# A graph network's edge pass with its gate network stacked in pairs, comparison numbers in PSUM, and the first sums inside the one-hot stage

## The diff under test

The comparison numbers 0 to 127 are copied into PSUM, and the one-hot comparisons of the key stage, the edge pass and `tally` read them there in place of SBUF. The gate network takes two columns of edges at a time: transposes of 80 columns, and weights laid out twice on a block diagonal. TensorE does the sum of chunk n-2 at the end of a step, ScalarE does table, transposed attributes and activation of chunk n-1 in the step of chunk n, the message tile is doubled, and VectorE evicts the sums one step later. The scans, copies and the start of the first normalisation move into the one-hot stage, one piece per iteration, all on VectorE.

```diff
 # key stage
+        numbers = turned[:, 0:P]
+            ch.step(v.tensor_copy(numbers, k.iota[:]))
-                    v.tensor_tensor(hot[b][0], bc(blk[0][:, here], NT), rows_of(k.iota[:, 0:NT], C), ALU.is_equal)
+                    v.tensor_tensor(hot[b][0], bc(blk[0][:, here], NT), rows_of(numbers[:, 0:NT], C), ALU.is_equal)
...
-                    v.tensor_tensor(lane_hot[b], bc(loc[1][:, here], P), rows_of(k.iota[:], HC), ALU.is_equal)
+                    v.tensor_tensor(lane_hot[b], bc(loc[1][:, here], P), rows_of(numbers, HC), ALU.is_equal)
...
 # edge pass
-        val3 = ph.sb("val3", [P, COL, 3, RW], BF16)
+        val3 = [ph.sb(f"val3{b}", [P, COL, 3, RW], BF16) for b in two]
-        w1, w2, b1 = ph.sb("w1", [RBF, F]), ph.sb("w2", [F + 1, F]), ph.sb("b1", [F, 1])
+        w1, w2, b1 = ph.sb("w1", [2 * RBF, 2 * F]), ph.sb("w2", [2 * F + 1, 2 * F]), ph.sb("b1", [2 * F, 1])
+        numbers = ph.ps("numbers", [P, 512])[:, 0:P]
...
 # TensorE, in this order within a step
-                        for c in range(GR):
-                            ins = nc.tensor.transpose(ps_t[0:RBF, u, c * P:(c + 1) * P], attr[p][:, u, c * RBF:(c + 1) * RBF], k.ident[:])
+                        for c in range(PAIR):
+                            ins = nc.tensor.transpose(ps_t[0:2 * RBF, u * PAIR + c, :], attr[p][:, u, c * 2 * RBF:(c + 1) * 2 * RBF], k.ident[:])
...
-                            ins = mm(ps_2[:, (u * GR + c) * F:(u * GR + c + 1) * F], act1[0:F + 1, u, c * P:(c + 1) * P], w2[:], start=True, stop=True)
+                    for c in range(CHR * PAIR):
+                        ins = mm(ps_2[:, c * 2 * F:(c + 1) * 2 * F], act1[:, c, :], w2[:], start=True, stop=True)
...
-                        ins = mm(ps_1[0:F, u, :], w1[:], eT[:, u, :], start=True, stop=True)
-                    ins.then_inc(s_1, 1)
+                    mm(ps_1[0:2 * F].rearrange("p c g -> p (c g)"), w1[:], eT[:].rearrange("p c g -> p (c g)"), start=True, stop=True).then_inc(s_1, 1)
+                if live(n, 2):
+                    pe.wait_ge(s_val, n - 1)
...
 # VectorE
+                if live(n, 3):
+                    dve.wait_ge(s_seg, n - 2)
+                    v.tensor_reduce(k.parts[:, bass.ds((n - 3) * (CHR * RW), CHR * RW)].rearrange("p (u w) -> p u w", u=CHR),
...
-                    ch.step(v.tensor_tensor(hot_s8[o], bc(r[:, :, SL], P), rows_of(k.iota[:], COL), ALU.is_equal, saturate=False))
+                    ch.step(v.tensor_tensor(hot_s8[o], bc(r[:, :, SL], P), rows_of(numbers, COL), ALU.is_equal, saturate=False))
...
 # one-hot stage, VectorE, once per iteration n of 114
+                if n < WIDTH:
+                    ch.step(v.tensor_tensor_scan(parts[:, :, n], k.keep_u[:], parts[:, :, n], 0.0, ALU.mult, ALU.add))
+                elif n < WIDTH + NT:
+                    ch.wait()
+                    at = dve.value_load(k.erow[0:1, n - WIDTH:n - WIDTH + 1], min_val=0, max_val=NS - 1)
+                    ch.step(v.tensor_copy(k.agg[:, n - WIDTH, 0:WIDTH], k.parts[:, bass.ds(at * WIDTH, WIDTH)]))
...
+            norm.dve(dve, ch, t1[:], k.h[:], gain[:], bias[:])
...
 # tally
-                    ins = v.tensor_tensor(hot[b][:, u * GR:(u + 1) * GR, :], bc(k.dloc[:, bass.ds(n * (EX * GR) + u * GR, GR)], P), rows_of(k.iota[:], GR), ALU.is_equal)
+                    ins = v.tensor_tensor(hot[b][:, u * GR:(u + 1) * GR, :], bc(k.dloc[:, bass.ds(n * (EX * GR) + u * GR, GR)], P), rows_of(lanes[:], GR), ALU.is_equal)
```

More of the change, by code:

```diff
@@ L494, in _ @@
                     here = bass.ds((t * 2 + b) * C, C)
-                    v.tensor_tensor(hot[b][0], bc(blk[0][:, here], NT), rows_of(k.iota[:, 0:NT], C), ALU.is_equal)
-                    v.tensor_tensor(hot[b][1], bc(blk[1][:, here], NT), rows_of(k.iota[:, 0:NT], C), ALU.is_equal).then_inc(s_hot[b], 1)
+                    v.tensor_tensor(hot[b][0], bc(blk[0][:, here], NT), rows_of(numbers[:, 0:NT], C), ALU.is_equal)
+                    v.tensor_tensor(hot[b][1], bc(blk[1][:, here], NT), rows_of(numbers[:, 0:NT], C), ALU.is_equal).then_inc(s_hot[b], 1)
                 for b in range(2):
@@ L630, in _ @@
                     here = bass.ds((t * 2 + b) * HC, HC)
-                    v.tensor_tensor(lane_hot[b], bc(loc[1][:, here], P), rows_of(k.iota[:], HC), ALU.is_equal)
-                    v.tensor_tensor(block_hot[b], bc(blk[1][:, here], NT), rows_of(k.iota[:, 0:NT], HC), ALU.is_equal).then_inc(s_lanes[b], 1)
+                    v.tensor_tensor(lane_hot[b], bc(loc[1][:, here], P), rows_of(numbers, HC), ALU.is_equal)
+                    v.tensor_tensor(block_hot[b], bc(blk[1][:, here], NT), rows_of(numbers[:, 0:NT], HC), ALU.is_equal).then_inc(s_lanes[b], 1)
                 for b in range(2):
@@ L986, in edge_pass @@
         turn, wgt = ph.sb("turn", [P, COL]), ph.sb("wgt", [P, COL])
-        w1, w2, b1 = ph.sb("w1", [RBF, F]), ph.sb("w2", [F + 1, F]), ph.sb("b1", [F, 1])
+        w1, w2, b1 = ph.sb("w1", [2 * RBF, 2 * F]), ph.sb("w2", [2 * F + 1, 2 * F]), ph.sb("b1", [2 * F, 1])
         half = ph.sb("half", [P, 1])
-        eT, act1 = ph.sb("eT", [RBF, CHR, W]), ph.sb("act1", [64, CHR, W])
-        ps_t, ps_1 = ph.ps("ps_t", [P, CHR, 512]), ph.ps("ps_1", [P, CHR, 512])
+        PAIR = GR // 2
+        eT, act1 = ph.sb("eT", [2 * RBF, CHR * PAIR, P]), ph.sb("act1", [2 * F + 1, CHR * PAIR, P])
+        ps_t, ps_1 = ph.ps("ps_t", [P, CHR * PAIR, P]), ph.ps("ps_1", [P, CHR * PAIR, P])
+        numbers = ph.ps("numbers", [P, 512])[:, 0:P]
         ps_2, ps_s = (ph.ps(n, [P, 512]) for n in ("ps_2", "ps_s"))
@@ L1036, in _ @@
             sp.wait_ge(s_ones, 1)
[L1037 to L1040, removed]
+            for q in two:
+                f = slice(q * F, (q + 1) * F)
+                sp.dma_start(w1[q * RBF:(q + 1) * RBF, f], i["L0_gnn_F1W"]).then_inc(s_w, 16)
+                sp.dma_start(w2[f, f], i["L0_gnn_F2W"]).then_inc(s_w, 16)
+                sp.dma_start(w2[2 * F:2 * F + 1, f], i["L0_gnn_F2b"].rearrange("(a n) -> a n", a=1)).then_inc(s_w, 16)
+                sp.dma_start(b1[f, :], column(i["L0_gnn_F1b"])).then_inc(s_w, 16)
             def step(n, s, t):
@@ L1078, in _ @@
             mm = nc.tensor.matmul
-            pe.wait_ge(s_w, 64)
+            pe.wait_ge(s_w, 128)
             def step(n, s, t):
@@ L1102, in step @@
                     pe.sem_inc(s_pe_turn, 1)
-                    for u in range(CHR):
-                        for c in range(GR):
-                            ins = mm(ps_2[:, (u * GR + c) * F:(u * GR + c + 1) * F], act1[0:F + 1, u, c * P:(c + 1) * P], w2[:], start=True, stop=True)
+                    for c in range(CHR * PAIR):
+                        ins = mm(ps_2[:, c * 2 * F:(c + 1) * 2 * F], act1[:, c, :], w2[:], start=True, stop=True)
                     ins.then_inc(s_2, 1)
@@ L1118, in step @@
                     pe.sem_inc(s_pe_turn, 1)
+                    mm(ps_1[0:2 * F].rearrange("p c g -> p (c g)"), w1[:], eT[:].rearrange("p c g -> p (c g)"), start=True, stop=True).then_inc(s_1, 1)
+                if live(n, 2):
+                    pe.wait_ge(s_val, n - 1)
+                    after(pe, s_ev, n - 2)
+                    pe.sem_inc(s_pe_turn, 1)
                     for u in range(CHR):
-                        ins = mm(ps_1[0:F, u, :], w1[:], eT[:, u, :], start=True, stop=True)
-                    ins.then_inc(s_1, 1)
+                        for c in range(GR):
+                            ins = mm(ps_s[:, u * (3 * RW):(u + 1) * (3 * RW)], hot_s8[p][:, u * GR + c, :], val3[p][:, u * GR + c].rearrange("p j w -> p (j w)"),
+                                     start=(c == 0), stop=(c == GR - 1))
+                    ins.then_inc(s_seg, 1)
             steps(pe, step, 2)
@@ L1127, in _ @@
             a = nc.scalar.activation
-            act.wait_ge(s_w, 64)
+            act.wait_ge(s_w, 128)
             def step(n, s, t):
                 p, b = s % 2, s
-                st = n * CHR
+                if live(n, 1):
+                    act.wait_ge(s_dl, n)
+                    act.sem_inc(s_taken, 1)
+                    after(act, s_exp, n - 2)
+                    for u in range(CHR):
+                        block_i = act.value_load(k.irow[0:1, bass.ds((n - 1) * CHR + u, 1)], min_val=0, max_val=NT - 1)
+                        ins = a(table[1 - p][:, u], k.emb3[:, :, bass.ds(block_i * G, G)], ACT.Copy)
+                    ins.then_inc(s_table, 1)
+                    act.wait_ge(s_t, n)
+                    a(eT[:], ps_t[0:2 * RBF], ACT.Copy).then_inc(s_tc, 1)
+                if live(n, 2):
+                    act.wait_ge(s_2, n - 1)
+                    a(gate[p][:], ps_2[:, 0:COL * F].rearrange("p (c f) -> p c f", f=F), ACT.Copy).then_inc(s_2c, 1)
                 if live(n, 0):
@@ L1135, in step @@
                     after(act, s_kept[p], halves(s, t) * 32)
+                    after(act, s_t, n - 1)
                     a(wt[p][:], rows[b][:, :, WT], ACT.Copy)
@@ L1138, in step @@
```

(71 more changed lines are left out.)

## What the kernel has to compute

```python
gate = silu(edge_attr @ F1W + F1b) @ F2W + F2b            # 40 -> 48 -> 48 per edge
gate = gate + (emb[atom_z[src]] * (emb[atom_z[dst]] @ adapt)).sum(-1, keepdims=True)
cw = where(d < 6, 0.5 * (cos(pi * d / 6) + 1), 0)
mj = node_mult[dst]
msg = gate * h[dst] * (cw * mj)[:, None]
agg = segment_sum(msg, src); tot = clip(segment_sum(mj, src), 1e-8)
h = layernorm(h + agg / tot[:, None], gn, bn)
for i in range(4): ...       # attention layers over the same edges
# then: an MLP stage, a weighted sum stage, a plain sum stage
```

## Where the time went without the edit

| | before |
|---|---|
| median of 3 runs | 16660.92 us (16614.99 to 16723.33) |
| profiled execution | 16637.34 us, span 16635.7 us |
| PE / PEld busy | 58% / 46% |
| VectorE (DVE) busy | 67% |
| ScalarE (ACT) busy | 32% |
| GpSimd (POOL) busy | 56% |
| key stage, gathers | 123.8 to 2461.3 us |
| edge pass, transposes | 2486.4 to 5247.0 us |
| one-hot stage, comparisons | 5292.1 to 5881.3 us |

### One profiled run, no edit

How to read it: one execution, slowest core, us unless ns; L and a number is a source line. 1 busy time by engine, 2 the same in 40 slices (tenths; PEclk the granted TensorE clock), 3 DMA queues, 4 the chain that set the end, 5 groups by cost and what they waited for, 6 DMA issues and landing times. The chain is left out here.

```text
span 16635.7 us, 392824 instructions
## 1 busy us (share of the span) xinstructions
PE 9596.0 (58%) x115995; PEld 7636.4 (46%) x115995; DVE 11221.7 (67%) x27173; ACT 5368.0 (32%) x15471; POOL 9241.3 (56%) x11101
## 2 busy tenths in 40 slices
PE   2011008888885338975896599569926666543332
PEld 1011005444543037864885588468824444343332
DVE  6985006666665567985897599759954455369788
ACT  0000003333331015652663266336613433322222
POOL 7888777666665714431442244124427777637365
PEclk9855555555555569988997799789967878775765
DMA  3522335555556237644663566266622222262532
GB/s 109 176 71 80 98 101 102 102 102 103 102 101 69 53 108 215 175 127 173 181 174 89 203 174 175 64 234 175 174 58 62 62 66 63 49 201 71 144 112 54
DMA packets 1458570, 1976.56 MB, mean 119 GB/s; under 512 B 411908, under 2 KB 1125764, under 8 KB 1451465
## 3 DMA queue, kind: packets, MB, share of 16 engines
q1 hardware_dynamic: 1074622, 1326.66, 25.5%
q0 software_dynamic: 309216, 511.82, 18.0%
q10 hardware_dynamic: 74552, 135.95, 2.5%
HBM read 1245.74 MB, written 614.07 MB: 112 GB/s over the span
## 5 line engine op out<-in xcount | busy, mean ns | idle before, releaser
L681 POOL DMA_INDIRECT attend_rows<-key_rows,attend_fetch_now x1824 | 1749.2, 959 | 2060.2 <-PE attend_seg L1717 1732.5
L1761 ACT ACTIVATE attend_hot<-attend_lane_hot,attend_share 128x128 f32<-128x128 fp8e4 x7296 | 2228.6, 388 | 1244.6 <-DVE attend_share L1784 1213.4
L681 POOL DMA_INDIRECT edges_rows<-raw,edges_perm_now x1824 | 1866.6, 1023 | 883.9 <-issue 782.1
L681 POOL DMA_INDIRECT keys_rows<-table,keys_staged x1564 | 1848.4, 1182 | 470.7 <-issue 470.7
L1717 PE MATMUL attend_seg<-attend_rows,attend_hot 128*128 128x49 f32 x14592 | 1821.2, 279 | 126.2 <-ACT parts_layer L1765 83.5
L1717 PEld LDWEIGHTS attend_seg<-attend_rows,attend_hot 128*128 128x128 f32 x14592 | 1738.9, 196 | 211.8 <-issue 209.5
L681 POOL DMA_INDIRECT mlp_xin<-table,mlp_staged x1564 | 1510.4, 966 | 473.1 <-issue 472.5
L1088 PE MATMUL edges_ps_t<-ident,edges_attr 128*40 128x128 f32 x1824 | 427.8, 413 | 1433.7 <-ACT edges_attr L1137 1433.7
L681 POOL DMA_INDIRECT tally_rows<-rows_by_source,tally_origin_now x912 | 977.6, 1072 | 299.7 <-issue 234.0
L1704 PE MATMUL attend_qx<-attend_table,attend_oht 128*128 128x90 bf16 x21888 | 1098.5, 208 | 67.2 <-DMA attend_oht<-src_hots 65.0
L1801 DVE TENSOR_REDUCE attend_mraw<-attend_top 128x2 f32<-128x1024 f32 x912 | 1110.4, 1218 | 16.2 <-PE attend_top L1737 12.4
(11 more groups left out here) (543 smaller groups left out, 23436.7 us busy)
## 6 DMA issues: line engine op xcount, KB each, us to landing
key_rows<-expand_out SPq DMA_DIRECT2D x304, 624.0 KB
attend_ea<-edge_attrs SPq DMA_DIRECT2D x912, 160.0 KB
attend_table<-q SPq DMA_DIRECT2D x1832, 67.5 KB
expand_oht<-dst_hots SPq DMA_DIRECT2D x304, 384.0 KB, 3.9
attend_oht<-src_hots SPq DMA_DIRECT2D x912, 128.0 KB
attend_lane_hot<-src_hots_by_edge SPq DMA_DIRECT2D x912, 128.0 KB
raw<-keys_rows ACTq DMA_DIRECT2D x46, 2176.0 KB
rows_by_source<-spread_out SPq DMA_DIRECT2D x152, 576.0 KB, 4.8
```

Of the source, the lines that this page charges most:

```text
L681: return nc.gpsimd.indirect_dma_start(out=out, out_offset=None, in_=table, in_offset=bass.IndirectOffsetOnAxis(ap=index, axis=0))
L1761: ins = nc.scalar.activation(hot[p][:, u, c, :], lane_hot8[r][:, u, c, :], ACT.Copy, scale=share[p][:, u, c:c + 1])
```

## Expected

The prediction took a round of waits between TensorE, ScalarE and VectorE to bound the edge pass, and gathers to pace the key and one-hot stages. It summed 330 + 200 + 65 = 595 us to 16065 us, range 15890 to 16320 us.

## Timing with the edit

New time over old: 0.9619, so faster.

The changed kernel took 16029.29 us (median of 4 runs, 15984.29 to 16058.83) against 16651.91 us for the kernel before; the ratio of the means is 0.9619, with a 95% interval of 0.9579 to 0.9659. The profiled execution had a span of 16037.2 us, 598.5 us under the span before.

A forecast was written before the change was run, and what follows sets the result against it.

The forecast's parts named there:

- Key stage, forecast 200 us: Key stage: gathers slowed while comparisons run return to 1.25 us each with numbers in PSUM, 150 + 53 us, about 200 us.
- Edge pass, forecast 330 us: Edge pass: most of TensorE's wait goes and GpSimd sets the pace, 1.45 us saved on each of 228 chunks, 330 us.
- Tally, forecast zero: Both tallies: reading the comparison numbers from PSUM was counted as a gain of zero.
- One-hot stage, forecast 65 us: One-hot stage: 50.1 us of scans fit VectorE's idle time, about 15 us of copies and turnover go too, 65 us.

## Looking back

### Why the prediction was right in sum, and where it was wrong in parts

The forecast was 16065 us, in a range of 15890 to 16320 us, and the kernel took 16029.29 us.

**The main cause.** The change made 3.81% (ratio 0.9619) from two parts of similar size. Comparison numbers in PSUM, alone on the kernel before, gave the ratio 0.9807: 16345.51 against 16670.41 us, 325 us. They hardly speed VectorE up (the key stage's comparison of 128x2176 takes 2.41 us instead of 2.42); they stop it from holding GpSimd's gathers where those set the pace. All the rest of the change, with the numbers left in SBUF, gave the ratio 0.985: 16407.7 us, 263 us. Most of that is the edge pass, whose round of waits got shorter than its gathers: from its first to its last gather it took 2746.9 us before, 2571.7 us with the numbers in SBUF and 2487.6 us with both parts. Merging the first sums into the one-hot stage adds about 57 us.

**Key stage, forecast 200 us, measured 199.2 us.** The step was to compare the gathers started in a stretch with comparisons (185 in 381 us) with what 1.25 us each would give. After the change 306 gathers started in the same stretch. With the numbers put back into SBUF the stage took 2337.6 us again, so the cause is shown. The gathers that started under these comparisons took 199.1 us more than 0.944 us each before, and 0.1 us more after. All gathers of the stage together still take 173 us more, 46 us of that under two comparisons of 114x3200 that read SBUF as before.

**Edge pass, forecast 330 us, measured 259.3 us: right mechanism, one term missing.** The forecast said that a round of waits between TensorE, ScalarE and VectorE bounds a chunk of 12.06 us, and that after the change the gathers pace it at 10.0 us plus 0.6 us for what VectorE delays. The bound was right: with only the numbers in PSUM the old edge pass kept its 2746.7 us, although its gathers were busy for 65.7 us less. The delays were right too: gathers held while they run come to 8 x (1017 - 944) ns = 0.58 us per chunk. But the chunk after the change is (1854.6 + 636.5) / 228 = 10.93 us and not 10.6. What is left, about 0.4 us per chunk, is idle time above the usual 0.30 us between gathers (636.5 / 228 = 2.79 us against 8 x 0.30 us), and it isn't spread over the chunks: four stops of GpSimd in the last ten chunks (13.19, 22.16, 23.14 and 8.03 us) make 65 of 89 us. The forecast gave all 228 chunks one pace; these stops are nearly all of the 71 us that it missed. In the second of them:

```profile
4642.04 0.75 DVE L1208 TENSOR_SCALAR edges_oht<-edges_row,edges_lane 128x1024 fp8e4<-128x1024 bf16 x1 [14.91 <-DMA edges_row<-src_lanes]
...
4657.33 1.09 POOL L684 DMA_INDIRECT edges_rows<-raw,edges_perm_now  x1 [22.16 <-issue]
```

VectorE waited 14.91 us for a row that a DMA brings, and GpSimd's stop of 22.16 us began within that wait. The kernel before has four stops of over 5 us near its end as well, 38 us in all. Why the transfers ran late there stays open. The 0.58 us are gathers held by VectorE's instructions that the change left alone, such as the last step of the split (L881, 31 us in all), the 128x1024 one-hot (L1208, 31 us) and the gate's addition (L1224, 29 us).

**What shortened the round.** The forecast named stacking and new order together. With the stacking undone and the order kept, the edge pass took 2511.0 us; with the old order and the stacking, 2497.2 us; with both, 2487.6 us. Neither half is needed for the other: either brings the round down to about the pace of the gathers, which are the next limit.

**Tally, forecast zero, measured 95 us: the missed step.** The forecast counted the two tallies as zero. Their gathers went from 977.6 + 299.7 to 882.6 + 299.5 us, and with the numbers put back into SBUF they went to 968.3 + 300.2 us. That the numbers are the cause is shown; the way is another than in the key stage. The tally comparison never held the gathers, even with both inputs in SBUF: of 442 gathers that started under it there, none took over 1.05 us. The timeline with the numbers in SBUF, two neighbouring chunks:

```profile
15008.04 0.95 POOL L684 DMA_INDIRECT tally_rows<-rows_by_source,tally_origin_now  x1 [0.30 <-DVE tally_origin_now L2565]
15008.05 1.38 DVE L2578 TENSOR_TENSOR tally_rows<-tally_rows,tally_parts 128x1152 f32<-128x1152 f32 x1
...
15009.35 3.77 DVE L2580 TENSOR_TENSOR tally_hot<-dloc,iota 128x512 bf16<-128x512 f32 x6
...
15010.55 0.95 POOL L684 DMA_INDIRECT tally_rows<-rows_by_source,tally_origin_now  x1 [0.30 <-issue]
...
15013.23 1.36 DVE L2584 TENSOR_TENSOR tally_parts<-tally_rows,tally_parts 128x1152 bf16<-128x1152 f32 x1
15014.31 1.10 POOL L684 DMA_INDIRECT tally_rows<-rows_by_source,tally_origin_now  x1 [0.30 <-issue]
...
15015.65 1.36 DVE L2578 TENSOR_TENSOR tally_rows<-tally_rows,tally_parts 128x1152 f32<-128x1152 f32 x1
15015.71 2.10 POOL L684 DMA_INDIRECT tally_rows<-rows_by_source,tally_origin_now  x1 [0.30 <-DVE tally_origin_now L2565]
```

What holds them is above all the subtraction L2578, and only when it is clearly ahead: the gather that starts 0.01 us ahead of it takes 0.95 us, and the one that starts 0.06 us behind it takes 2.10 us. Counted in the timelines of the first tally, 37 of 456 gathers took over 1.8 us before the change, and 1 after. The second subtraction, L2584, holds one gather of each chunk for a shorter time (1.10 us here, 0.99 us below). Of the 95 us, about 79 come from gathers that start under the first subtraction and 17 from those under the second. With PSUM the comparisons are a little shorter (mean 677 against 695 ns, six per chunk), and the gather comes first:

```profile
14603.74 1.36 DVE L2584 TENSOR_TENSOR tally_parts<-tally_rows,tally_parts 128x1152 bf16<-128x1152 f32 x1
14604.92 0.99 POOL L684 DMA_INDIRECT tally_rows<-rows_by_source,tally_origin_now  x1 [0.30 <-issue]
...
14606.22 0.95 POOL L684 DMA_INDIRECT tally_rows<-rows_by_source,tally_origin_now  x1 [0.30 <-DVE tally_origin_now L2565]
14606.27 1.36 DVE L2578 TENSOR_TENSOR tally_rows<-tally_rows,tally_parts 128x1152 f32<-128x1152 f32 x1
```

That this shift of about 0.1 us per chunk is what decides the order is read from the timelines; no run isolated it.

**One-hot stage, forecast 65 us, measured 57 us.** The scans fit into VectorE's idle time, as forecast. The time from the last gather to the layers fell by 74.5 us, from 112.1 to 37.6 us; with only the numbers in PSUM it was 111.5 us. The gathers gave 17.1 us back, since their mean rose from 944 to 978 ns: the forecast's condition, that the scans don't hold them up, was not quite met, and 26 gathers that started under a scan took over 1.05 us.

The edge pass came out 71 us smaller than forecast and the tally 95 us larger; the two misses nearly cancel, and the sum is closer than its parts deserve.

### What to carry to other kernels

Where GpSimd's gathers set the pace, look for gathers that take longer than the shortest ones, and for the VectorE instruction that ran when they started; moving one of its two inputs to PSUM can free them without making VectorE faster. Such a gain is worth something only where the gathers are the limit: the same edit took 65.7 us off the gathers of the old edge pass and nothing off its time, and was worth 84 us in the new one. Before one pace is taken for a whole stage, look at its last chunks: four stops at the end of the new edge pass cost 65 us. When two edits shorten the same round, try each alone, since the next limit may take what the second would bring.

### What was not expected of the hardware

- A comparison of bf16 lanes with f32 numbers, both inputs in SBUF, left the tally's gathers at 0.95 us (none of 442 held), while one of f32 with f32 in the key stage stretched them to 2.96 us. The Trainium skill, SBUF — State Buffer, "Who interferes with whom", has VectorE instructions with two SBUF inputs contend with GpSimd instructions that read SBUF; the key stage agrees (2.96 us), the tally comparison does not (0.95 us), and there the measurement decides. Why the two differ is open.
- A few hundredths of a microsecond between the starts of two instructions decide whether a gather is held. In the tally with the numbers in SBUF, gathers that started up to 0.045 us behind the subtraction still took 0.95 us, and those from 0.046 us on were held (2.10 us at 0.06 us behind). The gathers held by it ended 0.82 us past the subtraction's end, close to the 0.81 us in the key stage; an undisturbed gather takes 0.94 us.
